# A new engine order in the narrow attentions: the first two score chunks of a pair in the step that makes its q and k

**Trace summary.** The page is one execution under the profiler, slowest core; times in us unless marked ns, Lnnn a source line. Parts: engine busy times, 40 slices in busy tenths (PEclk is TensorE's granted clock), DMA queues, the critical chain, the costliest instruction groups (busy, mean ns, idle before and its releaser), DMA issues.

```text
span 466.0 us, 8832 instructions; the slowest of 8 cores (458.0 to 466.0 us)
## 1 busy us (share of the span) xinstructions
PE 387.8 (83%) x3329; PEld 309.5 (66%) x3329; DVE 318.1 (68%) x744; ACT 226.1 (49%) x377; POOL 197.5 (42%) x242
## 2 busy tenths in 40 slices
PE   2757877979999998889999979586867888898785
PEld 1335456658898987779999978354545665566464
DVE  2778566756886876846677745977758766464786
ACT  3357651542534555442223222457647777656432
POOL 3446792332322464211435232737446445344432
PEclk9899896988999999999999989959888999758999
DMA  6500000000360000110388400000000000000001
GB/s 127 161 1 1 2 1 0 1 7 1 113 168 1 1 1 2 32 31 1 77 92 92 92 0 2 1 0 8 8 2 8 7 2 1 1 2 0 1 11 37
DMA packets 13206, 12.83 MB, mean 28 GB/s; under 512 B 4219, under 2 KB 11563, under 8 KB 12780
## 3 DMA queue, kind: packets, MB, share of 16 engines
q1 hardware_dynamic: 13164, 12.26, 13.1%
HBM read 9.64 MB, written 2.62 MB: 26 GB/s over the span
## 4 chain that ended last, share of the span: by engine, by line
PE 58%; DVE 17%; ACT 8%; issue 8%; POOL 6%; DMA 1%; SPq 1%; POOLq 0%; DVEq 0%; ACTq 0%
PE banks L1279 6%; PE banks L425 5%; PE banks L414 5%; PE banks L957 3%; PE banks L1264 3%; PE banks L1265 3%; PE banks L1266 3%; PE banks L441 3%; PE banks L993 3%; ACT narrow_b_k_wide L502 3%; POOL narrow_b_scores L348 2%; DVE narrow_b_scores L554 2%; PE banks L968 2%; PE banks L935 2%; POOL narrow_a_scores L348 2%
## 5 line engine op out<-in xcount | busy, mean ns | idle before, releaser
L348 POOL TENSOR_TENSOR narrow_b_scores<-narrow_b_scores,narrow_b_row_max 128x1024 f32<-128x1024 f32 (+1 forms) x32 | 49.7, 1559 | 45.0 <-DVE narrow_b_row_max L560 45.0
L425 PE MATMUL banks<-ident,narrow_b_scores 128*128 128x128 f32 (+1 forms) x256 | 41.3, 314 | 13.1 <-ACT narrow_b_probsT L484 11.5
L1324 ACT ACTIVATE moe_gate<-banks 128x512 f32<-128x512 f32 x32 | 19.1, 597 | 62.1 <-PE banks L1266 62.0
L425 PEld LDWEIGHTS banks<-ident,narrow_b_scores 128*128 128x128 f32 (+1 forms) x256 | 33.4, 166 | 22.0 <-issue 18.2
L883 POOL TENSOR_TENSOR cross_probs<-cross_exps,cross_inv_sums 128x616 f32<-128x616 f32 x16 | 19.5, 1219 | 64.3 <-DVE cross_inv_sums L1150 64.3
L348 POOL TENSOR_TENSOR narrow_a_scores<-narrow_a_scores,narrow_a_row_max 128x1024 f32<-128x1024 f32 x16 | 30.3, 1900 | 32.9 <-DVE narrow_a_row_max L560 32.9
L1390 DVE TENSOR_TENSOR moe_hidden<-moe_gate,banks 128x512 f32<-128x512 f32 x32 | 22.0, 686 | 25.4 <-ACT moe_gate L1324 25.1
L484 ACT COPY narrow_b_probsT<-banks 128x1024 f32<-128x1024 f32 (+1 forms) x32 | 32.2, 1005 | 14.2 <-PE banks L425 14.2
L478 ACT ACTIVATE narrow_b_scores<-narrow_b_scores 128x1024 f32<-128x1024 f32 (+1 forms) x32 | 28.7, 897 | 15.1 <-POOL narrow_b_scores L348 15.0
L1279 PE MATMUL banks<-moe_wd,moe_hidden 128*128 128x128 f32 x256 | 34.7, 279 | 0.8 <-DVE moe_hidden L1390 0.5
L1279 PEld LDWEIGHTS banks<-moe_wd,moe_hidden 128*128 128x128 f32 x256 | 31.6, 194 | 1.6 <-issue 0.8
(11 more groups left out here) (277 smaller groups left out, 1136.2 us busy)
## 6 DMA issues: line engine op xcount, KB each, us to landing
bias_lines<-self_line SPq DMA_DIRECT2D x1, 2048.0 KB, 23.9
moe_gate_raw<-in_moe_gate SPq DMA_DIRECT2D x1, 1024.0 KB, 5.6
moe_up_raw<-in_moe_up SPq DMA_DIRECT2D x1, 1024.0 KB, 9.5
moe_wd<-in_moe_down SPq DMA_DIRECT2D x1, 1024.0 KB, 11.8
self_bias<-bias_lines SPq DMA_DIRECT2D x1, 1024.0 KB, 7.5
x_all<-in_x SPq DMA_DIRECT2D x4, 128.0 KB, 5.4
self_w<-in_self_w SPq DMA_DIRECT2D x2, 256.0 KB, 3.1
cross_w_raw<-in_cross_wq SPq DMA_DIRECT2D x1, 512.0 KB, 7.5
```

The source lines that it names most:

```text
L348: pool.tensor_tensor(scores, scores, self.buf.row_max[:, chunk, :].unsqueeze(2).to_broadcast([TOK, 8, self.KL]), ALU.subtract).then_inc(se ...
L425: last = pe.transpose(self.banks_probsT[0:self.KL, h * TOK:(h + 1) * TOK], self.buf.scores[:, chunk, h, 0:self.KL], self.core.ident[:, :])
```

**Old kernel.**

| what | value |
|---|---|
| time, median of 3 runs | 469.15 us (467.18 to 469.16) |
| profiled execution | 467.88 us |
| its span, slowest core (core 2) | 466.0 us (cores 458.0 to 466.0) |
| PE busy | 387.8 us (83%) |
| DVE busy | 318.1 us (68%) |
| ACT busy | 226.1 us (49%) |
| POOL busy | 197.5 us (42%) |
| chain that ended last | PE 58%, DVE 17%, ACT 8%, issue 8%, POOL 6% |

**Computes.**

```python
x = x + _L0_attn_ref(_layernorm(x), ...)    # self0: narrow, causal
x = x + _L0_xattn_ref(_layernorm(x), ...)   # cross0: 16 heads of width 64
x = x + _L0_ffn_ref(_layernorm(x), ...)     # moe: 8 experts
x = x + _L1_attn_ref(_layernorm(x), ...)    # self1: narrow, relative bias
x = x + _L1_xattn_ref(_layernorm(x), ...)   # cross1: narrow, 77 keys, mask
x = x + _L1_ffn_ref(_layernorm(x), ...)     # columns

def narrow(x):                              # each narrow attention
    q, k, v = heads(x @ Wq + bq), heads(c @ Wk + bk), heads(c @ Wv + bv)   # c: x or the context
    scores = einsum('bhqd,bhkd->bhqk', q, k) * scale + bias
    probs = softmax(scores)
    return merge(einsum('bhqk,bhkd->bhqd', probs, v)) @ Wo + bo
```

**Modification.** All four compute engines get a new order inside a step of the narrow attentions. The instructions are the same. A pair that is neither "lean" (the last pair of self0 and of cross1, which uses one pair of score banks) nor "late" (the first pair of self1, a new list) has its chunks 0 and 1 multiplied and biased in quarter 3 of the step in which it is `front`; chunks 2 and 3 follow in quarters 1 and 2 of its `middle` step. `copy_probsT` of chunk 1 and `weigh_values` of chunk 0 go from the end of the middle step to the start of the back step. `transpose_heads` stands ahead of `transpose_probs` of chunk 1. `add_bias` goes on POOL from the front step to the middle step.

The diff, without the blocks of lean pairs and the lines that name the owners of the pairs:

```diff
@@ -596,66 +596,95 @@
             upcoming.load_context(sync, upcoming_pair)
...
     def gpsimd(self, pool, t, r):
...
-        if r == 1 and front:
-            front.add_bias(pool, front_pair)
-        if middle:
-            middle.subtract_max(pool, middle_pair, r)
...
+        if r == 0:
+            if middle:
+                middle.add_bias(pool, middle_pair)
+            if middle:
+                middle.subtract_max(pool, middle_pair, 0)
+        if r == 1:
+            if middle:
+                middle.subtract_max(pool, middle_pair, 1)
+        if r == 2:
+            if middle:
+                middle.subtract_max(pool, middle_pair, 2)
+        if r == 3:
+            if middle:
+                middle.subtract_max(pool, middle_pair, 3)
...
     def tensor(self, pe, t, r):
...
-        if middle and middle_pair in middle.lean_pairs:
-            middle.multiply_scores(pe, middle_pair, [r])
-            yield True
-        elif middle and r % 2 == 0:
-            middle.multiply_scores(pe, middle_pair, [r, r + 1])
-            yield True
+        lean = middle and middle_pair in middle.lean_pairs
+        early = front and front_pair not in front.lean_pairs and front_pair not in front.late_pairs
+        late = middle and middle_pair in middle.late_pairs
         if r == 0:
...
+            if late:
+                middle.multiply_scores(pe, middle_pair, [0, 1])
+                yield True
+            if back:
+                back.weigh_values(pe, back_pair, 0)
+                yield True
             if back:
                 back.weigh_values(pe, back_pair, 1)
                 yield True
+            if back:
                 back.transpose_probs(pe, back_pair, 2)
-                yield True
-                back.transpose_sums(pe, back_pair, 0)
                 yield True
             if front:
                 front.project_qk(pe, front_pair)
                 yield True
+            if back:
+                back.transpose_sums(pe, back_pair, 0)
+                yield True
         if r == 1:
...
+            if middle and not lean:
+                middle.multiply_scores(pe, middle_pair, [2, 3])
+                yield True
             if back:
                 back.transpose_probs(pe, back_pair, 3)
                 yield True
+            if back:
                 back.weigh_values(pe, back_pair, 2)
                 yield True
             if front:
                 front.project_v(pe, front_pair)
                 yield True
         if r == 2:
...
             if back:
                 back.weigh_values(pe, back_pair, 3)
                 yield True
             if middle:
                 middle.transpose_probs(pe, middle_pair, 0)
                 yield True
-            if back:
-                if not middle:
...
-                    yield True
-                back.transpose_sums(pe, back_pair, 1)
-                yield True
             if upcoming:
                 upcoming.transpose_xn(pe, upcoming_pair)
                 yield True
+            if back:
+                back.transpose_sums(pe, back_pair, 1)
+                yield True
         if r == 3:
...
+            if early:
+                front.multiply_scores(pe, front_pair, [0, 1])
+                yield True
+            if back:
+                back.transpose_heads(pe, back_pair)
+                yield True
             if middle:
                 middle.transpose_probs(pe, middle_pair, 1)
-                yield True
-            if back:
-                back.transpose_heads(pe, back_pair)
-                yield True
-            if middle:
-                middle.weigh_values(pe, middle_pair, 0)
                 yield True
             if back:
                 back.project_out(pe, back_pair)
@@ -664,13 +693,19 @@
     def scalar(self, act, t, r):
...
-        if r == 0 and back:
-            back.exp_scores(act, back_pair, 3)
-            yield True
-            back.copy_sumsT(act, back_pair, 0)
-            yield True
-            back.copy_probsT(act, back_pair, 2)
-            yield True
+        if r == 0:
+            if back:
+                back.copy_probsT(act, back_pair, 1)
+                yield True
+            if back:
+                back.exp_scores(act, back_pair, 3)
+                yield True
+            if back:
+                back.copy_sumsT(act, back_pair, 0)
+                yield True
+            if back:
+                back.copy_probsT(act, back_pair, 2)
+                yield True
         if r == 1:
             if front:
                 front.copy_qk(act, front_pair)
@@ -691,17 +726,16 @@
             if middle:
                 middle.exp_scores(act, middle_pair, 1)
                 yield True
-                middle.copy_probsT(act, middle_pair, 0)
-                yield True
             if upcoming:
                 upcoming.copy_xnT(act, upcoming_pair)
+                yield True
+            if middle:
+                middle.copy_probsT(act, middle_pair, 0)
                 yield True
         if r == 3:
             if middle:
                 middle.exp_scores(act, middle_pair, 2)
                 yield True
-                middle.copy_probsT(act, middle_pair, 1)
-                yield True
             if back:
                 back.copy_headsT(act, back_pair)
                 yield True
@@ -709,35 +743,83 @@
     def vector(self, dve, t, r):
...
-        if middle and middle_pair in middle.lean_pairs:
-            middle.add_bias_to_scores(dve, middle_pair, r)
-            yield True
-        elif middle and r % 2 == 0:
-            middle.add_bias_to_scores(dve, middle_pair, r)
-            yield True
-            middle.add_bias_to_scores(dve, middle_pair, r + 1)
-            yield True
-        if r == 0 and back:
+        lean = middle and middle_pair in middle.lean_pairs
+        early = front and front_pair not in front.lean_pairs and front_pair not in front.late_pairs
+        late = middle and middle_pair in middle.late_pairs
+        if r == 0:
...
+            if late:
+                middle.add_bias_to_scores(dve, middle_pair, 0)
+                yield True
+                middle.add_bias_to_scores(dve, middle_pair, 1)
+                yield True
+            if middle and not lean:
+                middle.find_max(dve, middle_pair, 0)
+                yield True
+            if middle and not lean:
+                middle.find_max(dve, middle_pair, 1)
+                yield True
             if not middle:
...
                 yield True
-            back.divide_by_sums(dve, back_pair, 0)
-            yield True
-        if middle:
-            middle.find_max(dve, middle_pair, r)
-            yield True
-        if r == 2 and back:
-            back.divide_by_sums(dve, back_pair, 1)
-            yield True
-        if r == 1 and upcoming:
-            upcoming.normalise(dve, upcoming_pair)
-            yield True
-        if r == 3 and back:
             if not middle:
...
                 yield True
-            back.add_output(dve, back_pair)
-            yield True
+            if back:
+                back.divide_by_sums(dve, back_pair, 0)
+                yield True
+        if r == 1:
...
+            if middle and not lean:
+                middle.add_bias_to_scores(dve, middle_pair, 2)
+                yield True
+            if upcoming:
+                upcoming.normalise(dve, upcoming_pair)
+                yield True
+            if middle and not lean:
+                middle.find_max(dve, middle_pair, 2)
+                yield True
+        if r == 2:
...
+            if middle and not lean:
+                middle.add_bias_to_scores(dve, middle_pair, 3)
+                yield True
+            if back:
+                back.divide_by_sums(dve, back_pair, 1)
+                yield True
+            if middle and not lean:
+                middle.find_max(dve, middle_pair, 3)
+                yield True
+        if r == 3:
...
+            if early:
+                front.add_bias_to_scores(dve, front_pair, 0)
+                yield True
+            if early:
+                front.add_bias_to_scores(dve, front_pair, 1)
+                yield True
+            if not middle:
...
+                yield True
+            if back:
+                back.add_output(dve, back_pair)
+                yield True
...
 class WideAttention:
@@ -2027,7 +2109,7 @@
     second_buffers = NarrowBuffers(core, "narrow_b", 3, 10, 21)
     self1 = NarrowAttention(core, narrow, second_buffers, "self1", 3, 1, part("self1"), scale, 1.0, last_front=12,
                             buffer_set=2, setup_psum=[core.psum[:, 0, 0:C], core.psum[:, 0, 256:512]],
-                            relative={"table": d["self1_table"], "onehot": d["onehot"],
+                            late_pairs=(0,), relative={"table": d["self1_table"], "onehot": d["onehot"],
                                       "lines": lines},
                             guards={
```

(49 more changed lines are left out.)

**Forecast.** It took one latency chain, run once per step with no engine full, to bound the narrow attentions. Savings of about 10, 2, 4.5 and 4 us, called 20, less 2, gave 451 us, range 439 to 463.

**Effect.** New time over old: 0.9421, so faster.

The kernel now takes 441.3 us (median of 4, 440.83 to 442.65) against 469.15 us (467.18 to 469.63). The ratio is 0.9421, 95% interval 0.938 to 0.9462: 27.9 us are saved by the medians, 5.8% by the ratio.

The account below looks back on a forecast made before the run.

Parts of the forecast that it names:

- What bounds the step: Narrow attentions' steady steps: no engine full, one latency chain run once per step; self1 step 18.37 us, PE busy 13.71.
- That the change breaks it in two: Narrow attentions: chunks 0 and 1 multiplied and biased a step early, second scores no longer following project_v; no work removed.
- freed step end: End of the step: copy_probsT 1 and weigh_values 0 leave the front of project_out, copy_headsT waits one copy less; unsized.
- Three self1 steps: Self1 steps of 16.4 to 18.4 us, forecast to save about 10 us in all.
- 13.5 to 14: Self1 step length forecast after the change, in us, set by DVE's 13.0 plus small waits.
- The step mixed with the expert mixture: A fourth self1 step, running beside the expert mixture, forecast to save about 2 us.
- About 4: Saving forecast for self0, in us, from its step of 17.00 us with DVE at 11.56.
- Filling and draining: Filling and draining steps keep their number; 2 us taken off the forecast saving for them.
- The cross1 step: Forecast to close at about 11.4 us, set by PE's 10.9; three such steps save about 4.5 us.
- The way to 476 us: Slower case: third bias add's new place delays early scores, heads, project_out; ten steps grow 0.7 us each; slower chance 0.09.

**Why the prediction was right, and where its sizes were off.**

The main cause of the gain is that both halves of the narrow attentions' scores left the one chain of waits that ran round all engines once per step. In self1 it takes both. The table has steps at the same granted clock of TensorE, 1.00: the step of self1 from its last pair's `copy_qk` to the next, and a cross1 step, on cores of each kernel that had that clock.

| kernel | self1 step, us | cross1 step, us | time, us |
|---|---|---|---|
| before | 16.28 | 12.94 | 468.5 |
| before, first half (chunks 0 and 1) moved into the step ahead | 15.21 | 12.20 | 453.95 |
| before, second half (chunks 2 and 3) multiplied ahead of `project_v` | 15.70 | 12.26 | 456.77 |
| before, with only the end of the step new | none at 1.00 | 12.47 | 466.2 |
| full change with the old end of the step, so both halves moved | 13.72 | 12.00 | 443.04 |
| full change with the second half back | 14.73 | 11.71 | 459.07 |
| full change with the first half back | 14.02 | 11.54 | 447.08 |
| full change | 13.07 | 11.09 | 441.3 |

In the self1 step one half alone saves 1.1 or 0.6 us, both together 2.6, the full change 3.2: with one half moved, a chain still closes once per step. Of the two, the second half is the one that the full change can spare least, 1.66 us of the step against 0.95. In cross1 the parts simply add: alone the halves and the end save 0.74, 0.68 and 0.47 us, the full change 1.85. In whole times the two halves alone save 14.7 and 11.7 us and both together 25.6, which looks like a sum, but only by accident: of the 14.7 us, 7.0 lie behind the last `copy_qk`, where the slowest core had a granted clock of 0.98 in place of 0.85, and only 3.1 in the three self1 steps, where both halves together save 11.4.

Point by point:

- **What bounds the step.** The forecast said that no engine is full and that one chain, from k_wide on ScalarE through `project_v`, the second scores, maximum 2 and its subtraction to `project_out`, sets the step. Right: with the first half alone moved, the chain still ran through exactly these, and with the second half put back in the full change it returned. The chain sets the step at a full clock too: on core 7 of the kernel before, with 1.00, a self1 step takes 16.3 us while its fullest engine, VectorE, is busy 12.7.
- **That the change breaks it in two.** Right. On the slowest cores the self1 steps went from 18.0, 17.8 and 15.6 us to 12.6, 13.1 and 12.8 us, and VectorE is busy in 12.2 to 12.9 of them.
- **Which part does it.** The forecast named three parts without weighing them and gave the freed step end as much room as the rest. By the time of the kernel that part is worth the least: put into the kernel before alone it saved 2.4 us (466.2 us), and with the old end back in the full change it took 1.7 us more (443.04 us). So it is in a self1 step, 0.65 us when put back; in a cross1 step, 0.91 us, it is worth more than either half there. In the kernel before a copy left the chain ahead of `project_out`, but the moved `weigh_values`, which had run where TensorE had time to spare, came into it behind `project_out`.
- **The sizes.** The terms come to 20.5 us, taken as 20, less 2; the spans of the slowest cores show 27.0, the medians of all eight cores 24.6 (462.1 to 437.5). Three self1 steps, "about 10 us", measured 13.0 on the slowest cores. The steps closed at 12.6 to 13.1 us and not at 13.5 to 14, since nothing of note was added to VectorE's own busy time. But some 2.8 of the 13.0 us go with the clock: the slowest core before had 0.91 and 0.90 in the first two steps, and four other cores, with 1.00 in them, took 48.6 us for the three in place of 51.5, 10.2 above the 38.4 after. The forecast had no term for the clock; that "about 10" is close to the share of the order is partly luck. The step mixed with the expert mixture, "about 2", gave 3.9 on the slowest cores and 1.1 by the medians.
- **self0.** About 4 was forecast, and 4.4 us were saved up to self1's first pair on the slowest cores. The agreement is luck: by the medians of the eight cores it is 8.0 us, and 5.5 us already at self0's last `copy_qk`, so this term was too small. It rests on a step of 17.00 us, and from one `copy_qk` to the next a step of self0 took 17.9 us before and 12.8 after.
- **Filling and draining.** 2 us were taken off for these steps. On the slowest cores they were not lost: from the output add of cross1's second pair to the end it is 64.16 us before and 64.54 us after. No size follows from that: over the eight cores this stretch took 58.1 to 65.8 us before and 64.5 to 65.8 after. The cross1 step (about 11.4, measured 11.1 on every core) was sized well.
- **The way to 476 us.** The forecast's way to a slower kernel was that the third bias add, in its new place, holds up the early scores. It does: they waited 1.15 us for it in the self1 step from 316.58 us. TensorE has that time to spare in self1, since VectorE is the full engine, and no step grew.

What stays open is how the last few microseconds divide among the small reorderings (`transpose_sums` behind `project_qk`, `copy_xnT` ahead of `copy_probsT` 0, the bias of the output on GpSimd a step later), which were not tried alone, and why self0 gained more than was forecast.

**What to carry to other kernels.**

When no engine is full but the step is long, follow the chain of waits once round and count how many times it enters each in-order engine; the moves that pay take a whole stage out of the round, by doing half of it a step earlier or ahead of an unrelated stage, until one engine's own busy time is the step. Moving an operation out of a gap into the chain is paid for, even where it makes room for another. Put each part into the old order alone and take each out of the new alone: the two answers differ where several chains are nearly equal. Compare the steps that were changed, on cores with the same granted clock, and not only the whole time: here a stretch behind them moved by up to 10 us between kernels with the clock in it.

**What the runs showed of the hardware.**

**VectorE's normalise waits for GpSimd's subtraction.** The two `normalise` instructions of a step (L139, 128x128, SBUF to SBUF) take 0.60 us together where GpSimd is idle, at 249.51 us of the kernel after, yet 2.03 us in a self1 step. From the kernel after's chain of waits, and from its timeline (start, us, engine, line, op):

```profile
249.51 0.60 DVE narrow_b_xn L139 x2
```

```profile
319.50 3.76 POOL L348 TENSOR_TENSOR narrow_b_scores<-narrow_b_scores,narrow_b_row_max 128x1024 f32<-128x1024 f32 x2
...
320.44 1.22 DVE L554 TENSOR_TENSOR narrow_b_scores<-banks,self_bias 128x1024 f32<-128x1024 f32 x1
321.57 2.03 DVE L139 TENSOR_SCALAR narrow_b_xn<-x_all,moments,rstd 128x128 f32<-128x128 f32 x2
```

GpSimd's two subtractions end at 319.50 + 3.76 = 323.26 us. The first normalise starts inside the second of them and ends at 323.34, 0.08 us behind it, and the second normalise then takes its usual 0.34. In the other self1 and cross1 steps of this kernel the first normalise ends about 0.08 us behind a subtraction too (310.27 and 310.19, 336.42 and 336.33). The bias add (L554), which reads PSUM and SBUF, took its 1.22 us beside the same subtractions. So about 1.4 us (2.03 less 0.60) of the 13.07 us step that VectorE now sets is this wait. It is not new: in the self1 step from 332.70 us of the kernel before the pair took 1.70 us. The Trainium skill, "SBUF — State Buffer", section "SBUF: two separate sides", says that VectorE in a two-port mode and GpSimd share one port pair, and that whichever starts first holds it for the whole instruction. The trace agrees in that normalise, started second, waits to the subtraction's end at 323.26 us; that normalise runs in such a mode no run here shows. A place for normalise with GpSimd idle was not tried.

**TensorE's granted clock, and what it is worth here.** On the slowest core before, three self1 steps had a mean granted clock of 0.91, 0.90 and 0.89; a mean of its two levels, 1.2 and 2.4 GHz; after, it was 1.00 in them on all eight cores, all at 2.4 GHz. TensorE's busy time for nearly the same matmuls fell from 13.3, 13.2 and 12.7 us to 11.6, 11.6 and 11.1. Before, it stood idle 2.73 and 2.59 us ahead of `project_out` at 326.63 and 344.64 us:

```profile
344.64 1.07 PE L469 MATMUL banks<-self_w,narrow_b_heads_outT 128*128 128x128 f32 x4 [2.59 <-ACT narrow_b_heads_outT L528]
```

Behind the second of these gaps four score matmuls took 1.24 us, where eight took 1.14 at 335.69 us. The gaps alone do not decide it: core 7 of the same kernel stood idle 2.59 and 2.10 us at the same two places and had a granted clock of 1.00 in both steps. Its two steps took 16.4 and 16.3 us, against 18.0 and 17.8 on the slowest core, so the lower clock cost about 1.6 us a step. In the stretch behind the last `copy_qk`, with the same program on every core, it is more: on the eight cores of the kernel before it took from 67.9 us at a granted clock of 1.00 to 75.6 us at 0.80. The Trainium skill, "TensorE: Matmul & The Clock Gate", section "What's actually happening", calls the lower of its two levels the default and has activity release it. The trace agrees where those gaps are gone, with 1.00 on all eight cores; on core 7, with the gaps and 1.00, it shows that they need not bring the lower level back.
